# Down zero points taken as rows by VectorE instead of turned by TensorE, and both zero products of the last chunk placed together

**Trace summary.** One profiled execution on the slowest core, in us unless ns is written; L12 is line 12 of the kernel. 1 busy time (PEld: TensorE's weight loads), 2 busy tenths in 40 slices (PEclk: granted clock), 3 DMA queues, 4 the chain that ended last, 5 costly groups with the idle time before them and its releaser, 6 DMA issues.

```text
span 52.9 us, 991 instructions; the slowest of 8 cores (52.4 to 52.9 us)
## 1 busy us (share of the span) xinstructions
PE 47.6 (90%) x242; PEld 28.9 (55%) x242; DVE 33.9 (64%) x75; ACT 21.8 (41%) x43; POOL 20.8 (39%) x51
## 2 busy tenths in 40 slices
PE   1999889889999999799999999999999999999700
PEld 1767768573565755143352455263368788888400
DVE  0006777799657999779799999998395770010420
ACT  0901956550643698364392537199310004002000
POOL 3797189920469906857001962008062000000000
PEclk9999999999999999999999999999999999999999
DMA  0293899899930000000000000000000000000041
GB/s 0 65 333 101 170 298 241 223 310 285 291 142 0 19 0 0 0 0 6 0 0 0 0 0 0 0 0 0 12 0 0 0 0 0 0 0 0 0 145 53
DMA packets 1589, 3.57 MB, mean 67 GB/s; under 512 B 176, under 2 KB 816, under 8 KB 1456
## 3 DMA queue, kind: packets, MB, share of 16 engines
q1 hardware_dynamic: 1440, 3.44, 23.3%
q10 hardware_dynamic: 144, 0.07, 0.4%
HBM read 3.25 MB, written 0.26 MB: 66 GB/s over the span
## 4 chain that ended last, share of the span: by engine, by line
PE 76%; DMA 6%; DVE 5%; issue 4%; POOL 1%; ACT 1%; DVEq 1%; ACTq 0%; POOLq 0%
PE psum L703 38%; PE psum L724 18%; DMA ctx<-ctx_in 6%; PE psum L676 4%; PE psum L665 3%; DVE stats L355 3%; PE psum L718 2%; PE psum L757 2%; PE psum L672 2%; PE psum L785 2%; PE psum L711 1%; PE psum L769 1%; PE psum L837 1%; ACT x2T L581 1%; PE psum L803 1%
## 5 line engine op out<-in xcount | busy, mean ns | idle before, releaser
L703 PE MATMUL psum<-w,x2T 128*128 128x512 f32 (+2 forms) x48 | 21.6, 567 | 0.2 <-ACT x2T L581 0.2
L703 PEld LDWEIGHTS psum<-w,x2T 128*128 128x128 f32 x48 | 8.1, 189 | 7.2 <-issue 6.6
L409 DVE SCALAR_TENSOR_TENSOR w<-words,psum 128x512 f32<-128x512 uint8 (+1 forms) x19 | 10.9, 622 | 1.2 <-PE psum L676 0.7
L724 PE MATMUL psum<-w_down,hiddenT 128*128 128x266 f32 (+1 forms) x40 | 9.5, 386 | 0.0
L724 PEld LDWEIGHTS psum<-w_down,hiddenT 128*128 128x128 f32 x40 | 7.3, 190 | 1.8 <-issue 0.7
L417 DVE SCALAR_TENSOR_TENSOR w_down<-down_words,psum 128x512 f32<-128x512 uint8 (+1 forms) x9 | 5.6, 684 | 2.1 <-PE psum L672 2.0
L565 ACT ACTIVATE pool_scales<-psum 128x512 f32<-128x512 f32 (+1 forms) x7 | 4.0, 578 | 5.8 <-PE psum L676 4.8
L271 POOL TENSOR_TENSOR w<-pool_words,pool_scales 128x512 f32<-128x512 bf16 (+1 forms) x5 | 5.5, 1103 | 2.2 <-ACT pool_scales L565 1.7
L274 POOL TENSOR_TENSOR w_down<-pool_words,pool_scales 128x512 f32<-128x512 bf16 x2 | 2.3, 1162 | 5.5 <-ACT pool_scales L565 5.5
L657 PE MATMUL psum<-const-bfloat16-1.0 128*128 128x256 bf16 x14 | 3.1, 418 | 1.1 <-PEq L101 1.1
L593 ACT ACTIVATE hiddenT<-psum 128x512 f32<-128x512 f32 (+1 forms) x3 | 1.7, 562 | 5.2 <-PE psum L718 5.2
(11 more groups left out here) (117 smaller groups left out, 66.3 us busy)
## 6 DMA issues: line engine op xcount, KB each, us to landing
words<-words_in SPq DMA_DIRECT2D x2, 512.0 KB, 6.7
down_words<-down_in SPq DMA_DIRECT2D x1, 1024.0 KB, 10.1
words<-words_in SPq DMA_DIRECT2D x1, 352.0 KB, 4.1
ctx<-ctx_in SPq DMA_DIRECT2D x1, 256.0 KB, 3.1
x<-x_in SPq DMA_DIRECT2D x1, 256.0 KB, 3.0
table_words<-tables_in SPq DMA_DIRECT2D x1, 130.5 KB, 3.1
zq<-zeros_in SPq DMA_DIRECT2D x1, 128.0 KB, 4.5
out<-y SPq DMA_DIRECT2D x1, 128.0 KB, 1.9
```

Of the source, the lines that this page charges most:

```text
L409: dve.scalar_tensor_tensor(out=w_gu[c][gu][:, t, 0:WIDTH[c]], in0=byte(words[c][:, gu, :], t), scalar=-CENTRE, in1=gather_bank(n)[:, 0:WID ...
L703: mm = pe.matmul(psum[:, acc_bank[c][gu], 0:width], x2T[:, t, :], w_gu[c][gu][:, t, 0:width], start=(t == 0), stop=(t == KT - 1), skip_gro ...
L724: return pe.matmul(down_ps[half][:, 0:width], hiddenT[:, i, :] if stationary is None else stationary, w_down[:, i, at:at + width], start=( ...
```

**Old kernel.**

| what | value |
|---|---|
| time, median of three runs (lowest, highest) | 54.54 us (54.38, 54.73) |
| profiled execution: time, span of the slowest core | 54.46 us, 52.9 us |
| span of the other cores | 52.4 to 52.9 us |
| TensorE products, busy | 47.6 us (90% of the span) |
| VectorE, ScalarE, GpSimd, busy | 33.9, 21.8, 20.8 us |
| TensorE's share of the chain that ended last | 76% |
| granted clock of TensorE | 1.0 on seven cores, 0.998 on one |
| VectorE: hidden values of the last chunk, start and length | 39.72 us, 0.74 us |
| TensorE: these turned, start | 43.10 us |
| VectorE: last three down weights, start and length | 41.40 us, 1.88 us |
| VectorE: copy of the ten sums, start; idle before it | 47.43 us, 4.15 us |
| ScalarE: copy of the turned zero rows | 32.19 us, 0.59 us |

**Computes.**

```python
# one batch entry: x, ctx are 128 x 512; weights are 4-bit, packed 8 to a word
def dequant(qweight, scales, qzeros, g_idx):   # groups of 128 rows
    w = (qweight >> 4 * k) & 15
    z = ((qzeros >> 4 * k) & 15) + 1
    return (w - z[g_idx]) * scales[g_idx]
n = layernorm(x)
sim = ctx @ n.T * 128 ** -0.5
x = x + tanh(g_xattn) * softmax(sim, axis=0) @ ctx
n = layernorm(x)
h = silu(n @ Wgate) * (n @ Wup)                # 512 -> 1376, 4 groups
out = x + tanh(g_ffn) * (h @ Wdown)            # 1376 -> 512, 10 groups
```

**Modification.** The load of zero words shrinks to the gate and up columns, and a new load brings for down three rows for each of the ten groups: the scales, the zero words and the shifts. GpSimd's zero chain covers 88 columns instead of 128, its placing of the down zeros is gone, and it clears rows 96 to 127 of the third down tile instead of the tile that was to be turned. TensorE's four transposes and ScalarE's copy of the result are gone; VectorE shifts, masks and scales the rows in place behind its last weights, and the copy of the ten sums takes the sign over. TensorE issues the last chunk's two zero products together behind gather group seven, where one stood behind group six; ScalarE's last tanh goes behind its last scale copy, and VectorE's last gate behind three more weights.

```diff
-    zeros_in = dram("zeros_in", [P, 2, COLS], I32)
+    zeros_in = dram("zeros_in", [P, 2, GU_COLS], I32)
+    down_rows_in = dram("down_rows_in", [GD, 3, D], I32)
...
             sp.dma_start(down_words[:, :, :], down_in).then_inc(down_loaded, 16)
+            sp.dma_start(zero_rows[SPARE:SPARE + GD, :, :], down_rows_in).then_inc(rows_loaded, 16)
...
-            pool.memset(down_zeros_to_turn[:, :, :], 0.0).then_inc(turn_cleared, 1)
+            pool.wait_ge(turn_cleared, 2)
+            pool.memset(down_weight(2)[SPARE:P], 0.0).then_inc(rows_cleared, 1)
+            pool.wait_ge(rows_cleared, 1)
...
             form(0)
-            pool.wait_ge(turn_cleared, 3)
-            pool.tensor_copy(down_zeros_to_turn[:, :, SPARE:SPARE + GD], zero_parts[:, 0, GU_COLS:COLS].rearrange("p (b g) -> p b g", g=GD)).then_inc(down_zeros_placed, 1)
             form(1)
...
             for n in (24, 25, 26):
                 weight(n)
-            gate(2)
             for n in (28, 29, 30):
                 weight(n)
+            gate(2)
             form_hidden(2)
             for n in (32, 33, 34):
                 weight(n)
+            dve.wait_ge(rows_loaded, 16)
+            dve.tensor_tensor(zero_rows[rows, 1, :], zero_rows[rows, 1, :], zero_rows[rows, 2, :], ALU.logical_shift_right).then_inc(row_step, 1)
+            dve.wait_ge(row_step, 1)
+            dve.tensor_scalar(zero_rows[rows, 1, :], zero_rows[rows, 1, :], table_words[rows, C_NIBBLE:C_NIBBLE + 1], None, ALU.bitwise_and).then_inc(row_step, 1)
+            dve.wait_ge(row_step, 2)
+            dve.wait_ge(rows_cleared, 1)
+            dve.scalar_tensor_tensor(out=down_weight(2)[rows], in0=split(zero_rows[rows, 1, :]), scalar=1.0 - CENTRE,
+                                     in1=split(zero_rows[rows, 0, :].bitcast(F32)), op0=ALU.add, op1=ALU.mult).then_inc(down_zeros_made, 1)
...
-            dve.tensor_copy(hidden[:, 2, SPARE:SPARE + GD], down_ps[0][:, HOT:SECOND]).then_inc(down_sums_copied, 1)
+            dve.tensor_scalar(hidden[:, 2, SPARE:SPARE + GD], down_ps[0][:, HOT:SECOND], -1.0, None, ALU.mult).then_inc(down_sums_copied, 1)
...
-            act.wait_ge(down_zeros_turned, 1)
-            act.activation(down_weight(2)[SPARE:P], split(down_zeros_ps)[SPARE:P], ACT.Copy).then_inc(down_zeros_copied, 1)
             centre_words(5)
             copy_scales(5)
-            gate_tanh(2)
             copy_hidden(1)
             centre_words(6)
             copy_scales(6)
+            gate_tanh(2)
             copy_hidden(2)
...
-            pe.wait_ge(down_zeros_placed, 1)
-            pe.wait_ge(hiddenT_copied, 1)
-            for b in range(BLOCKS):
-                mm = pe.transpose(down_zeros_ps[:, b * P:(b + 1) * P], down_zeros_to_turn[:, b, :], ident[:, :])
-            mm.then_inc(down_zeros_turned, 1)
-
             project(18)
             project(19)
             pe.wait_ge(pick_down_copied, 1)
             gather_group(6)
-            zeros_part(2, 0).then_inc(projected, 1)
-            pe.wait_ge(down_zeros_copied, 1)
+            pe.wait_ge(hiddenT_copied, 1)
             project(20)
             turn_hidden(1)
             project(21)
             project(22)
             gather_group(7)
-            zeros_part(2, 1)
+            for gu in range(2):
+                mm = zeros_part(2, gu)
+                if gu == 0:
+                    mm.then_inc(projected, 1)
             project(23).then_inc(projected, 1)
...
             wait_formed(GU_JOBS + 2)
+            pe.wait_ge(down_zeros_made, 1)
             pe.wait_ge(last_copied, 1)
```

More of the change, by code:

```diff
@@ L124, in build_program @@
         tables = table_words[:, :].bitcast(F32)
-        zq = sb("zq", [P, 2, COLS], I32)
+        zq = sb("zq", [P, 2, GU_COLS], I32)
         scales = tables[:, C_SCALES:C_SCALES + COLS]
@@ L128, in build_program @@
         scale_left = sb("scale_left", [P, COLS], F32)
-        z_words, z4 = sb("z_words", [P, COLS], I32), sb("z4", [P, COLS], I32)
-        z_float = sb("z_float", [P, COLS], F32)
-        zero_parts = sb("zero_parts", [P, PARTS, COLS], F32)
+        z_words, z4 = sb("z_words", [P, GU_COLS], I32), sb("z4", [P, GU_COLS], I32)
+        z_float = sb("z_float", [P, GU_COLS], F32)
+        zero_parts = sb("zero_parts", [P, PARTS, GU_COLS], F32)
         to_turn = sb("to_turn", [P, UNITS, GROUPS, ROWS], BF16)
         zeros_to_turn = sb("zeros_to_turn", [P, 2, BLOCKS, P], BF16)
-        down_zeros_to_turn = sb("down_zeros_to_turn", [P, BLOCKS, P], F32)
+        zero_rows = sb("zero_rows", [P, 3, D], I32)
         table = sb("table", [P, 7, D], BF16)
@@ L184, in build_program @@
         turned_sums_ps = psum[:, 1, HALF:HALF + P]
-        down_zeros_ps = psum[:, 0]
         turn_ps = [psum[:, 0], psum[:, 1], psum[:, 2]]
@@ L226, in build_program @@
              "down_scales_placed", "table_turned", "table_copied", "down_table_turned", "down_table_copied"))
-        (z_unpacked, zero_step, zeros_placed, zeros_turned, zeros_copied, down_zeros_placed, down_zeros_turned, down_zeros_copied) = (sem(n) for n in (
-            "z_unpacked", "zero_step", "zeros_placed", "zeros_turned", "zeros_copied", "down_zeros_placed", "down_zeros_turned", "down_zeros_copied"))
+        (z_unpacked, zero_step, zeros_placed, zeros_turned, zeros_copied, rows_loaded, rows_cleared, row_step, down_zeros_made) = (sem(n) for n in (
+            "z_unpacked", "zero_step", "zeros_placed", "zeros_turned", "zeros_copied", "rows_loaded", "rows_cleared", "row_step", "down_zeros_made"))
         (unpacked, gathered, w_formed, pool_words_centred, pool_scales_copied, pool_formed) = (sem(n) for n in (
@@ L316, in _ @@
             pool.wait_ge(zero_step, 1)
-            pool.tensor_tensor(zero_parts[:, 0, :], z_float[:, :], scales, ALU.mult).then_inc(zero_step, 1)
+            pool.tensor_tensor(zero_parts[:, 0, :], z_float[:, :], scales[:, 0:GU_COLS], ALU.mult).then_inc(zero_step, 1)
             for n in range(2):
                 pool.wait_ge(zero_step, n + 2)
-                pool.tensor_tensor(zero_parts[:, n + 1, 0:GU_COLS], zero_parts[:, n, 0:GU_COLS], high_half(zero_parts[:, n, 0:GU_COLS]),
+                pool.tensor_tensor(zero_parts[:, n + 1, :], zero_parts[:, n, :], high_half(zero_parts[:, n, :]),
                                    ALU.subtract).then_inc(zero_step, 1)
@@ L353, in _ @@
         def _(dve):
+            rows = slice(SPARE, SPARE + GD)
             def bn_stats(n, rows):
@@ L415, in weight @@
                     dve.wait_ge(unpacked, 10)
-                rows = SPARE if i == 2 else P
-                dve.scalar_tensor_tensor(out=down_weight(i, rows), in0=split(byte(down_words[0:rows, slot, :], t)), scalar=-CENTRE,
-                                         in1=split(gather_bank(n)[0:rows, :]), op0=ALU.add, op1=ALU.mult).then_inc(w_formed, 1)
+                filled = SPARE if i == 2 else P
+                dve.scalar_tensor_tensor(out=down_weight(i, filled), in0=split(byte(down_words[0:filled, slot, :], t)), scalar=-CENTRE,
+                                         in1=split(gather_bank(n)[0:filled, :]), op0=ALU.add, op1=ALU.mult).then_inc(w_formed, 1)
             def unpack_zeros():
@@ L950 @@
     words[:, C_NIBBLE] = 15
+    order = column_order(1)
     zeros = np.zeros((P, 2, COLS), np.int32)
@@ L954 @@
     zeros[:, 1] = by_unit(*(np.tile(4 * (np.arange(n, dtype=np.int32) % PACK), (g, 1)) for n, g in ((INTER, GI), (INTER, GI), (D, GD))))
-    order = column_order(1)
+    down_rows = np.zeros((GD, 3, D), np.int32)
+    down_rows[:, 0] = np.asarray(L0_ffn_down_scales).view(np.int32)[:, order]
+    down_rows[:, 1] = np.repeat(np.asarray(L0_ffn_down_qzeros), PACK, axis=1)[:, order]
+    down_rows[:, 2] = 4 * (order % PACK)
     gu = np.stack([np.asarray(L0_ffn_gate_qweight), np.asarray(L0_ffn_up_qweight)], 1)
@@ L964 @@
         down[:, 2 + c] = np.concatenate([dq[c * P // 2:(c + 1) * P // 2]] * 2)
-    shared = {"tables_in": words, "zeros_in": zeros, "down_in": down}
+    shared = {"tables_in": words, "zeros_in": np.ascontiguousarray(zeros[:, :, 0:GU_COLS]), "down_rows_in": down_rows, "down_in": down}
     for c, (lo, _) in enumerate(CHUNKS):
```

**Forecast.** TensorE was taken to bound the stretch: 0.44 us from the removed transposes plus 0.22 us from the moved zero product make 0.66 us, and 54.54 - 0.66 = 53.88 us. Predicted 53.9 us, range 53.5 to 54.3 us.

**After the run.** The edit cost 0.67% of the run time.

The changed kernel takes 54.99 us, the median of 13 executions, against 54.52 us before. The ratio is 1.0067, with a 95% interval of 1.0041 to 1.0093: slower by 0.7%, where 1.2% less was forecast, and outside of the range of 53.5 to 54.3 us. The two medians hold a few slow executions, more of them in the changed kernel (four of its thirteen), and the ratio leaves these out.

What follows compares the result with a forecast made beforehand.

Steps and rivals of the forecast that it cites:

- TensorE bounds the stretch: From about 22.5 us to the last product TensorE has no idle entry; work leaving its stream shortens the run, 0.66 us.
- The smaller gate and up chain on GpSimd: GpSimd's shortened gate and up zero chain: not waited for before, so its gain was counted as nothing.
- Other engines have room: Last chunk's hidden values ready at 40.6 us, needed about 42.4; VectorE's three row operations fit into 3.5 us; ScalarE loses 0.59.
- The feared way to the other side: Late rows or row operations delay VectorE's copy of the ten sums some 1.5 us, holding the last product: about 55.4 us.

**Why the prediction was wrong.**

**What decided it.** The forecast was 53.9 us, by 0.66 us less work on TensorE, and the kernel came out 0.7% slower. The work did go. What ate it is a collision some 10 us ahead of the edited part of TensorE's stream: with 88 instead of 128 columns in its zero chain (the steps that form the zero-point parts), GpSimd reaches the product of its first weight tile 0.13 to 0.19 us after VectorE has started to unpack the first words of the second chunk, instead of 0.55 to 0.69 us after. Both instructions read and write SBUF, and one of them waits for the other. Where VectorE waits, its unpack takes 1.28 or 1.29 us instead of 0.54 us, and TensorE's gather group three comes 0.85 us later (5.94 us after the transposes of the last scale tables instead of 5.09 us). With GpSimd's product held behind the unpack by one wait, the changed kernel took 54.07 us, ratio 0.992 to the kernel before; with the chain wide again and no wait added it took 54.16 us, ratio 0.9923; and the kernel before, with only its chain ahead of that product narrowed and the other columns done later, rose to 55.08 us, ratio 1.0104. That is the main cause, and it is shown in both directions.

The lines that carry it, of GpSimd and of VectorE (start, length, work; us), first on core 5 of the kernel before, then on core 5 of the changed kernel, where VectorE waits:

```profile
16.71 0.55 POOL L330 COPY zeros_to_turn<-zero_parts 128x12 bf16<-128x12 bf16 x2
17.22 0.85 POOL L271 TENSOR_TENSOR w<-pool_words,pool_scales 128x352 f32<-128x352 bf16 x1
...
16.66 0.54 DVE L396 TENSOR_SCALAR words<-words,table_words 128x512 int32<-128x512 int32 x1
```

```profile
17.07 0.86 POOL L272 TENSOR_TENSOR w<-pool_words,pool_scales 128x352 f32<-128x352 bf16 x1
...
16.93 1.29 DVE L399 TENSOR_SCALAR words<-words,table_words 128x512 int32<-128x512 int32 x1
```

**TensorE bounds the stretch, and its stream loses 0.66 us: right, a little oversized.** From gather group three to the start of the last products it took 26.73 us before (22.21 to 48.94) and 26.12 us after (23.28 to 49.40 on core 6, which collides, 22.36 to 48.48 on core 0, which does not): 0.61 us. The four transposes gave 0.44 us, the zero product beside its twin 0.22 us; 0.06 us came back in the two projections that now follow the bf16 transposes directly (1.87 instead of 1.81 us).

**The smaller gate and up chain on GpSimd was not waited for, and nothing was counted for it: the step that failed.** That nobody waits for an engine does not fix what its instructions meet. The trace of the kernel before showed the two engines in contact: GpSimd's last pair of small copies took 0.55 us there, beside the unpack, against 0.33 us ahead of it in the changed kernel, and this delay helped to keep the weight product off the unpack. The chain's end moved by only 0.36 us, 0.22 us of it that the pair no longer waited. On a core where the unpack waits, the term put at nothing came to 0.85 us on TensorE, more than the 0.61 us that the shorter stream gave back.

**Why 0.74 us of waiting became 0.85 us on TensorE.** The late unpack delays VectorE's splitting of the sums, for which TensorE waits. Its second-last step then starts beside GpSimd's second weight product (20.54 to 21.70 us on core 6), and the two last steps took 1.00 and 0.34 us instead of 0.34 and 0.69 us in the kernel before, 0.31 us more. That this is the same kind of wait was not tried by itself. The sums have some slack, and what is left reaches TensorE as idle times of 0.20 us where there was none and 0.74 us where there was 0.27 us.

**Why the slowest core decides.** GpSimd came first on five of eight cores in the profiled execution of the changed kernel, whose spans were 52.8 to 53.2 us; the three others had 52.0 to 52.2 us, which is about what was forecast for all (0.66 us under the 52.9 us of before).

**Which of the two waits.** On every core of the changed kernel's profiled execution one instruction kept its length and the other grew: the unpack to 1.28 or 1.29 us on five cores, or the weight product to 1.07 to 1.09 us on three, never both. The Trainium skill, page "SBUF — State Buffer", section "Who interferes with whom", has VectorE and GpSimd share one pair of ports, which a copy or an operation with a scalar on VectorE (the unpack is one) can take up as a whole. It says: "Issue order, not op shape, decides who blocks." The trace agrees that one passes and the other waits; the order of the recorded starts does not tell which, as the unpack's record starts first on all eight cores and the unpack waits on five of them. By this rule the shorter chain was a thing to look at before counting nothing for it.

**Other engines have room: right.** On the slowest core the hidden values of the last chunk were ready at 41.86 us, TensorE turned them at 43.56 us; on a core without the collision these were 40.94 and 42.64 us, near the forecast's 40.6 and 42.4 us. On the slowest core the row operations took 0.69, 0.49 and 0.69 us and ended at 45.92 us, and VectorE then idled 1.98 us ahead of the sums. The feared way to the other side, a late end of the row operations, did not happen; put into the kernel before, they left it at 54.55 us, ratio 1.0015.

**From the span to the time: a second miss.** The forecast took the gain in the span for the gain in the time. The changed kernel is 1.73 to 1.81 us over its longest span, the kernel before 1.48 to 1.59 us. These are 0.23 us, by the medians of 1.77 and 1.54 us, that no line of the trace shows. In the kernel before, the row load alone (54.54 us, 1.51 to 1.57 us over the span) and VectorE's additions with it (1.49 to 1.59 us) do not bring it; in the changed kernel with the wait, keeping the rows in the tensor of the down words does not remove it (1.73 to 1.80 us). Its source stays open. The sum is -0.61 + 0.85 + 0.23 = +0.47 us on a core that collides. That is near the 0.51 us between the two profiled executions (54.46 and 54.97 us) and 0.1 us more than the ratio of 1.0067 gives (0.37 us); that difference is not explained. Without the collision it is -0.61 + 0.23 = -0.38 us, against -0.42 us with the wait added (54.07 against 54.49 us).

**What to carry to other kernels.**

When a change shortens work on an engine that nobody waits for, look up what its next long instruction will overlap on VectorE or GpSimd, and where one of the two was already held behind the other by a tenth or two of a microsecond, expect that the order can flip. If the order matters, fix it with a wait on the engine that has slack: here GpSimd's product still ended 0.27 us before TensorE used it (18.88 and 19.15 us), and one wait turned 0.7% slower into 0.8% faster. Look at the spans of all cores as well as of the slowest one, since two groups of cores in one execution (52.0 to 52.2 and 52.8 to 53.2 us) were here the mark of a race inside the program.

**What was not expected of the hardware.**

VectorE's record starts first in every case, and still it often waits. Over the fourteen cores on which the unpack and the weight product met, in one execution of each kernel (eight cores of the changed kernel, six of the kernel before with the narrow chain), GpSimd passed first whenever its product started 0.13 or 0.14 us after the unpack (six cores), VectorE whenever it was 0.16 us or more (six cores), and at 0.15 us it went either way (two cores). The order of the starts in the trace thus does not tell which engine passes, and in these two executions the gap that decides is about 0.15 us for this pair. The cost is lopsided: VectorE loses 0.74 us when it waits for a product of 0.86 us, GpSimd about 0.23 us when it waits for an unpack of 0.54 us.

In the kernel before one and the same operation on the sums takes 0.34 us and then 0.69 us; the longer one lies beside GpSimd's second weight product (20.33 to 21.50 us), which fits the same wait but was not tried by itself.
